# Attention and routed feed-forward: moving the projection of the next q and k to the end of each iteration

## What was changed

In each iteration the projections of q and k of pair i+2 stand behind the denominators of pair i-1, on TensorE and, with their copies, in ScalarE's and VectorE's order. The four stages follow each other without a break, so that eight groups of logits (four `scores`, four `max_scores`) stand in a row. The transpose of the next batch's x moves from iteration 5 to iteration 6, ahead of the routing's dot products. The order of bank uses is changed to match.

```diff
@@ bank_uses
         if not first:
             uses += {2: [("x1T", 0, "W1")], 5: [("rT", 0, "W1")],
                      7: [("places", 0, "W1"), ("totals", 0, "W0")]}.get(i, [])
-        if not (last and i >= 6):
-            uses += [("q", i + 2, "W0"), ("k", i + 2, "W1")]
         if i in VALUE_LAST:
             uses += [("v", VALUE_LAST[i], "W0")]
-        if i == 5 and not last:
+        if i == 6 and not last:
             uses += [("xT", 1, "W0")]
         if i == 6 and not first:
             uses += [("dots", 0, "W0")]
...
         if not (first and i == 0):
             uses += [("av", i - 1, "W1"), ("den", i - 1, "W0")]
+        if not (last and i >= 6):
+            uses += [("q", i + 2, "W0"), ("k", i + 2, "W1")]
@@ TensorE
                     stage(i, 0)
                     stage(i, 1)
-                    if not (last and i >= 6):
-                        if i == 6:
-                            pe.wait_ge(s["xT_hi_done"], b + 2)
-                            pe.wait_ge(s["xT_lo_done"], b + 2)
-                        bank_free("q", i + 2)
-                        project(work["W0"], "q", i + 2)
-                        bank_free("k", i + 2)
-                        project(work["W1"], "k", i + 2)
                     stage(i, 2)
                     stage(i, 3)
...
-                    if i == 5 and not last:
+                    if i == 6 and not last:
                         bank_free("xT", 1)
                         transpose_x(work["W0"], b + 1)
...
                         attend(i - 1, b)
                         bank_free("den", i - 1)
                         denominators(i - 1, b)
+                    if not (last and i >= 6):
+                        if i == 6:
+                            pe.wait_ge(s["xT_hi_done"], b + 2)
+                            pe.wait_ge(s["xT_lo_done"], b + 2)
+                        bank_free("q", i + 2)
+                        project(work["W0"], "q", i + 2)
+                        bank_free("k", i + 2)
+                        project(work["W1"], "k", i + 2)
@@ ScalarE
                     exponentials(i, 1, b)
-                    if not (last and i >= 6):
-                        high("q", i + 2, b)
-                        high("k", i + 2, b)
                     exponentials(i, 2, b)
                     exponentials(i, 3, b)
-                    if i == 5 and not last:
+                    if i == 6 and not last:
                         x_hi(b + 1)
...
                         out_copy(i - 1, b)
                         den_copy(i - 1, b, first)
+                    if not (last and i >= 6):
+                        high("q", i + 2, b)
+                        high("k", i + 2, b)
@@ VectorE
                         reciprocals(i - 2, b, first)
-                    if not (last and i >= 6):
-                        low("q", i + 2, b)
-                        low("k", i + 2, b)
...
-                    if i == 5 and not last:
+                    if i == 6 and not last:
                         x_lo(b + 1)
...
                         if i == 4:
                             normalise(b + 1, TILES * (b + 1))
+                    if not (last and i >= 6):
+                        low("q", i + 2, b)
+                        low("k", i + 2, b)
```

## What the kernel has to compute

```python
x = L0_attn_query                                   # (8, 512, 128)
x = x + attn(_layernorm(x), Wq, Wk, Wv, Wp, bp)
x = x + ffn(_layernorm(x), scale, centroids, up_w, down_w)

# attn
q = jnp.einsum('bnd,hde->bhne', query, Wq) * scale  # 16 heads of 64
k = jnp.einsum('bmd,hde->bhme', query, Wk)
v = jnp.einsum('bmd,hde->bhme', query, Wv)
logits = jnp.einsum('bhne,bhme->bhnm', q, k)
attn = jax.nn.softmax(logits, axis=-1)
out = jnp.einsum('bhnm,bhme->bnhe', attn, v)
return jnp.dot(out_by_token, Wp) + bp

# ffn: xn = rms_norm(x, scale); ids = argmin of the distance to 8 centroids;
# for the token's expert: up, a * silu(g), down; plus x
```

## The kernel as it stood

| | before |
|---|---|
| median of 3 runs | 1130.01 us (1128.09 to 1130.97) |
| the profiled execution: its own time, its span | 1130.36 us, 1128.6 us |
| TensorE (PE) busy | 994.8 us, 88% of the span |
| VectorE (DVE) busy | 669.0 us, 59% |
| GpSimd (POOL) busy | 661.6 us, 59% |
| ScalarE (ACT) busy | 514.6 us, 46% |
| mean granted TensorE clock | 0.954 |

### Profiler output for the unedited kernel

How to read it: one execution, slowest core, us unless ns; L and a number is a source line. 1 busy time by engine, 2 the same in 40 slices (tenths; PEclk the granted TensorE clock), 3 DMA queues, 4 the chain that set the end, 5 groups by cost and what they waited for, 6 DMA issues and landing times. The chain is left out here.

```text
span 1128.6 us, 16959 instructions
## 1 busy us (share of the span) xinstructions
PE 994.8 (88%) x5280; PEld 565.1 (50%) x5281; DVE 669.0 (59%) x1114; ACT 514.6 (46%) x831; POOL 661.6 (59%) x430
## 2 busy tenths in 40 slices
PE   2799999899989998999989998999899998952996
PEld 1455545555445454555545544554455554521885
DVE  3676537765387546764677547753776456634564
ACT  2445534455345544544445534543454454512442
POOL 0467656567466645666556756664666745654465
PEclk9899999899999999999989999999999998985899
DMA  7100000001000100001000100010000100134331
GB/s 149 22 20 20 21 21 20 11 22 45 10 19 19 38 10 19 19 24 33 19 10 20 40 17 19 19 38 10 19 19 20 39 20 11 29 120 133 98 106 41
DMA packets 78848, 39.36 MB, mean 35 GB/s; under 512 B 50001, under 2 KB 67541, under 8 KB 78816
## 3 DMA queue, kind: packets, MB, share of 16 engines
q1 hardware_dynamic: 68608, 30.53, 10.7%
q0 software_dynamic: 2816, 6.32, 1.6%
q10 hardware_dynamic: 7392, 2.10, 1.0%
HBM read 29.71 MB, written 9.20 MB: 34 GB/s over the span
## 5 line engine op out<-in xcount | busy, mean ns | idle before, releaser
L940 DVE TENSOR_REDUCE negmax<-logits 128x2 fp32r<-128x1024 f32 x256 | 313.0, 1225 | 347.5 <-PE logits L652 345.0
L1063 POOL TENSOR_TENSOR prob_sums<-probs 128x1024 f32<-128x1024 f32 x64 | 153.6, 2400 | 325.0 <-ACT probs L834 320.5
L1067 POOL TENSOR_TENSOR prob_sums<-prob_sums,probs 128x1024 f32<-128x1024 f32 x128 | 302.3, 2362 | 54.5 <-ACT probs L834 47.6
L834 ACT ACTIVATE probs<-logits 128x1024 f32<-128x1024 f32 x256 | 262.2, 1026 | 136.7 <-PE logits L671 122.3
L683 PE MATMUL W<-probs,V 128*64 128x512 f32 x1024 | 233.9, 599 | 1.1 <-DVE V L946 1.1
L652 PE MATMUL logits<-k_hi,q_hi 64*128 64x512 f32 x512 | 130.6, 508 | 6.6 <-DVE negmax L940 6.6
L683 PEld LDWEIGHTS W<-probs,V 128*64 128x64 f32 x1024 | 68.1, 136 | 131.0 <-issue 130.2
L839 ACT ACTIVATE out_T<-W 128x512 f32<-128x512 f32 x64 | 38.0, 594 | 199.2 <-PE W L683 199.2
L665 PE MATMUL logits<-q_hi,k_hi 64*128 64x512 f32 x512 | 118.3, 458 | 0.1
L652 PEld LDWEIGHTS logits<-k_hi,q_hi 64*128 64x128 f32 x512 | 79.7, 308 | 59.5 <-ACT probs L834 41.4
L671 PE MATMUL logits<-shift,one_row 64*128 64x512 f32 x512 | 108.0, 418 | 1.4 <-DMA shift<-negmax 1.4
(11 more groups left out here) (198 smaller groups left out, 1401.6 us busy)
## 6 DMA issues: line engine op xcount, KB each, us to landing
rden_rows<-rden_rows_dram SPq DMA_DIRECT2D x126, 128.0 KB, 2.9
rest<-sorted_rows_dram SPq DMA_DIRECT2D x40, 64.5 KB, 1.9
xb<-sorted_rows_dram SPq DMA_DIRECT2D x40, 64.0 KB, 1.9
sorted_rows_dram<-filling SPq DMA_DIRECT2D x16, 128.5 KB, 3.7
x_all<-in_x SPq DMA_DIRECT2D x8, 256.0 KB, 7.3
shift<-negmax SPq DMA_DIRECT2D x128, 2.0 KB, 2.0
up_raw<-in_up_w SPq DMA_DIRECT2D x1, 2048.0 KB, 9.9
den<-den_rows SPq DMA_DIRECT2D x126, 2.0 KB, 1.8
```

The costliest lines, as they stand in the source:

```text
L834: nc.scalar.activation(probs[:, p % 2, :, u, :], group[group_of("st", p, u)[1]][:, :, :], ACT.Exp, scale=0.125).then_inc(s["exp_done"], 1)
L940: nc.vector.tensor_reduce(negmax[:, p % SLOTS, :, j], group[group_of("mx", p if p else 8, j)[1]][:, :, :], AX.X, ALU.max, negate=True).the ...
L1063: nc.gpsimd.tensor_tensor(total, probs[:, p % 2, :, 0, :], probs[:, p % 2, :, 1, :], ALU.add).then_inc(s["sums_step"], 1)
L1067: nc.gpsimd.tensor_tensor(total, total, probs[:, p % 2, :, u, :], ALU.add).then_inc(s["sums_step"], 1)
```

## Measured

Change in run time: +16.5%.

The changed kernel takes 1316.4 us (1315.7 to 1317.5) against 1130.3 us before: a ratio of 1.165, 95% interval 1.163 to 1.167. It is slower by 186 us. The forecast was 1284 us, in a range of 1235 to 1360.

A forecast was written before the change was run, and what follows sets the result against it. TensorE was taken to set the pace: 2.4 us net at seven of eight boundaries, 0.8 at the eighth and 1.8 for x, given as 19.6 us a batch, times about 7.75 batches 152 us: 1282; predicted 1284, range 1235 to 1360.

The forecast's parts named there:

- The cost of an ordinary iteration: End of iteration: late q, q and k themselves, wait for W1 add 4.0 us; stages lose 1.6; 2.4 net at seven boundaries.
- Iteration 5, whose follower begins with logits: The eighth boundary of a batch, where the next iteration starts with logits, was to pay only 0.8 us.
- x beside the dot products: Transposed x, moved into the dot products' bank, was to add about 1.8 us a batch, estimated from a similar copy and subtraction.
- the norms ahead of k_lo: VectorE's norms stand ahead of k's low part in two iterations; a few us in all, widening the time upwards.
- The clock: New waits might bring slow TensorE stretches at each boundary, up to 1.5 us each, taking the time to 1360 us.
- The rival: Copies finish while TensorE works, bank waits vanish, 1.6 us gained in 62 iterations: 1031 us; any faster result was given 0.03.

## Looking back

### Why the direction and the mechanism were right and the size was short

**The main cause.** The projections were put where the two single PSUM banks that they write, W0 and W1, had just been filled or were wanted next. TensorE then had to wait twice at the end of an iteration: 0.76 us until ScalarE had copied the denominators out of W0, and 1.41 us until ScalarE and VectorE had taken k's high and low parts out of W1. In the old place, between the second and the third stage, neither bank was about to be used, and both copies ran behind logits that need other banks. With only the order of q and k swapped at the end of the iteration, so that both waits shrank, the kernel took 1227.5 us instead of 1316.4, and 1130.3 before the change. With only the values that open four of the eight iterations moved from right behind k to the middle of the stages, it took 1243.9 us. With the projections still at the end, but k ahead of q, these values in the middle, and four small VectorE operations of the routing moved out of the way, it took 1172.6 us.

**The cost of an ordinary iteration.** The forecast said 4.0 us added at the end, 1.6 us removed in the middle, 2.4 us net. Measured in the trace: 3.89 us added, 1.71 removed, 2.18 net. Its terms were near too: q begins 0.83 us late (0.9 forecast), q and k take 1.65 us (1.5), and TensorE then waits 1.41 us for k's low part (1.6). Iterations 0, 1, 2, 4 and 7 of a batch pay 2.2 to 2.6 us each. This step was right. Iteration 5, whose follower begins with logits, was to pay 0.8 us. It got 0.6 us longer, but this near hit is in part luck: the transposition of x, 0.58 us, left this iteration with the change. Without that it paid 1.2 us, because its stages, at the slow clock for a part, gave back only 1.25 us (8.55 us with the projections, 7.30 us after).

**The step that failed: x beside the dot products.** The forecast took 1.8 us a batch for the transposed x, which now goes through the same bank right ahead of the routing's dot products, by the copy and the subtraction alone. It did not ask what else would stand on VectorE ahead of that subtraction. Iteration 6 got 10.3 us longer, where 2.4 plus 1.8 were forecast. The dot products waited 5.11 us for this low part of x, because four operations on 128x8 elements, which had needed 0.62 us in a gap of GpSimd's work, now lay beside GpSimd's additions and took 4.24 us, with two maxima and the low part of x behind them. With these four operations moved behind the low part, the wait was 1.51 us, near the forecast, and the kernel took 1276.5 us, 40 us less. With x transposed at the end of iteration 5 instead, so that the dot products did not wait for it, the kernel took 1277.0 us. The low clock after the long wait is part of what iteration 6 lost: dot products and attention outputs took 7.9 us together (718.61 to 726.50), before 4.9 (607.51 to 612.42).

The Trainium skill, in "SBUF — State Buffer", section "Who interferes with whom", says that VectorE's `tensor_scalar` can run in a mode that needs the port pair it shares with GpSimd, and that whoever issues first holds the pair for the whole instruction while the other is blocked. The traces agree: the four operations are `tensor_scalar`; the first began at 711.46 during an addition of GpSimd and ended at 713.14, where the addition ended at 713.13; the longest single one took 2.37 us, as long as one addition (2.36 to 2.40 us), and the reductions of logits out of PSUM kept their 1.23 us beside the same additions. In which mode the four ran, no trace shows.

**A smaller miss: iteration 3.** It paid 4.6 us, not 2.4. There ScalarE has the squares of the routing ahead of its copies, and VectorE's normalising, beside GpSimd's additions, took 5.44 us against 4.65 before. q, which now waits for those copies, stood for 4.50 us, where the next values had stood for 3.23; half-pace matmuls followed until about 677. The larger part of the excess is this pace: q, k, the wait behind them, and the next values took 5.92 us (667.61 to 673.53), where an ordinary iteration needs 3.96 us (609.35 to 613.31). The forecast named the norms ahead of k_lo as a risk, but counted only a few microseconds for them in the whole kernel.

**The clock.** The forecast feared that the new waits would bring the slow clock at every boundary and let the range go to 1360 us for it. They did not: in a stretch of ordinary iterations, with waits of 0.76 and 1.41 us in each, the granted clock was 1.00. It fell behind the waits of 4.50, 3.80 and 5.11 us, where matmuls of 512 columns started every 0.43 us instead of every 0.23. That is the lower of two levels, 1.2 against 2.4 GHz. Before the change it had fallen too, behind waits of 3.23 and 2.35 us. The mean clock went from 0.954 to 0.919. The Trainium skill, in "TensorE: Matmul & The Clock Gate", section "What's actually happening", knows just these two levels, and by these two paces the trace agrees.

**The rival.** The other side was that the waits vanish and 1.6 us per iteration are left as gain, 1031 us. That reading left out that the projections need their time at the end too. Most of the 1.71 us is the projections' own time, which is only moved: from the first matmul for q to the next logits were 1.60 us. The unbroken row of stages itself saved 0.11 us, so that even without any wait the gain would have been, as an estimate, 0.11 us in 62 iterations, some 7 us.

**The sum.** The forecast put 19.6 us on a batch, but its own terms, seven times 2.4 us, 0.8 us and 1.8 us, add up to 19.4; and it named 1284 us where its sum gave 1282. Neither matters beside the misses. 27.3 us a batch came. Iteration 6 is 6.1 us of the difference, iteration 3 is 2.2 us, the rest are small differences of both signs. Over the kernel this is 186 us instead of 154. The share of the slow clock can be bounded: over a whole batch the granted clock was 0.97 before and 0.92 after, so if TensorE had worked all the time, 3.7 us of 122.9 and 12.0 us of 150.2 would be owed to it. The difference, about 8 of the 27.3 us, is an estimate of the most that the clock can have cost; 3.0 us are seen in iteration 6 and 2.0 us in iteration 3.

### What to carry to other kernels

When work is moved, read for each buffer it writes who filled it last and who wants it next: here a move of 1.6 us of matmuls beside the other users of two single banks made an ordinary iteration 2.2 us longer, since TensorE stood through the copies out of both banks. Where two results are computed one after the other, compute first the one whose bank is free already and is wanted first afterwards; swapping q and k alone was worth 89 us. More banks for the projections might hide the copies as well; that was not tried. And for every new wait, look at the whole queue of the engine that ends it: small operations that are free in one place can be held for several microseconds in another, as the four norms were.

### What the runs showed of the hardware

- Four VectorE operations of 128x8 elements took 0.62 us in a gap of GpSimd's work, and 4.24 us (in another run 4.35 us) beside its additions of 128x1024 elements. They were not slowed in proportion to their size: the first ended with the addition beside it (713.14 and 713.13), and the longest took 2.37 us, as long as an addition.
- After waits of 0.76 and 1.41 us TensorE kept its full clock; after 4.50, 3.80 and 5.11 us it ran at the lower level. In one execution two batches whose waits agree within 0.7 us took 139.6 and 145.0 us, with clocks of 0.98 and 0.93, so that a sum over waits alone does not settle the time to better than a few per cent here.
